# A gated dense layer that multiplies twice out of the PSUM bank instead of casting, with the kernel's step lists set anew

## The chip, the cores and the metric

The kernel runs on one core of one Trainium2 chip. The metric is the device time of one execution in microseconds. The engines go by the profile's names: PE (TensorE, matrix multiplications; PEld is its weight loading), DVE (VectorE), ACT (ScalarE), POOL (GpSimd) and SP (SyncE, which here only issues DMAs).

## What is computed

The input x has the shape (8, 512, 256) in float32. Four layers follow, each with a normalisation ahead and a residual addition behind.

```python
x = x + sparse_attention(layernorm(x))     # 16 heads, the 60% "sparsest" queries kept
x = x + ffn(layernorm(x))                  # block top-k ReLU layer
x = x + gated(layernorm(x))                # gated linear attention, then a dense SwiGLU layer
x = x + ffn(layernorm(x))                  # the same block top-k layer and weights again

# ffn: hidden 1024 = 16 blocks of 64; the router keeps the 4 best blocks of each token
h = relu(where(mask, x @ w1.T + b1, 0));  y = h @ w2.T + b2
# gated: axes swapped, so 8 recurrence steps over 512 "batch" rows
S = a_t * S + outer(k_t, v_t);  o_t = q_t @ S
x = x + (layernorm_per_head(o) * silu(xb @ wog.T + bog)) @ wo.T
n = rmsnorm(x)
x = x + (silu(n @ w_gate.T) * (n @ w_up.T)) @ w_down.T      # hidden 1024
```

## The kernel before

Every float32 product on TensorE is made of three passes over rounded parts: a value v is kept as a high part (v rounded to the fp32r format) and a low part (v minus the high part, rounded too), and high·high, high·low and low·high are added in PSUM. So each activation that goes into a matrix product has to be split: one instruction writes the high part, a later one the low part.

The attention fills about the first third of the time, and the change does not touch it. Behind it, all work is cut into *steps* with short names, and one list orders them for all engines: each engine walks the list and does its own part of a step, in the list's order, waiting on semaphores where it needs another engine's result. There are three lists. START is walked once: it holds the attention's projection and first block top-k layer in eight groups of 512 tokens, then the first two blocks of the gated layer. MERGED is the body of a loop of five turns, i = 2 to 6; a turn works on several of the eight blocks at once (the next block's projections and recurrence, this block's end of the recurrence, the last block's dense layer and second block top-k layer). CLOSE is walked once behind it. `run` walks them.

The names of steps:

- p0, p1 (projection of a group into slot 0 or 1): mask, T (transposition, high and low part), wo, x (addition).
- f0, f1 (block top-k layer in slot 0 or 1): ln (normalisation), T, rt (router on TensorE), lg (choice of the blocks on DVE), m0c and m1c (the first two hidden blocks' products), mk (mask), m0 to m7 (hidden block; ACT writes the ReLU's high part, DVE the low part at L1773), d0 to d7 (its product with w2, which waits for the low part), end (residual).
- z (gated layer's entry): ln, rms, T, o0 to o8 (projections k, q, v, gates), y (copy of the residual); og (output gate); rec0 to rec7 (recurrence: products on DVE at L1700, head sums on TensorE, weighting at L1718 and reduction at L1720 on DVE, decay on GpSimd at L1509).
- o: mean, ln, T, wo, rms (end of the gated attention); o.x is the hand-over: GpSimd adds the gated layer's output y to the residual x (`hand_over`, L1525), e.x the same for the last block (`last_over`, L1530).
- g (dense layer of a block; e for the last block): T, m0 to m7 (gate product on TensorE, SiLU on ACT into a buffer hf), u0 to u7 (up product on TensorE, then `gated` on DVE, then `low_h` on GpSimd), d0 to d7 (product with w_down), end.
- wt0 to wt12: splitting of the late weights; init0, init1: memsets; pads: zeros.

The dense layer's hidden block m goes as follows. TensorE computes the gate and the up product into two banks; there is one bank for the up product, so u(m+1) waits for the semaphore pd, which tells that the bank was read. `gated` (L1776 to 1786) multiplies hf by the bank in place (L1780, raises pd), waits that d(m−2) has read the buffers h (dm), and casts hf to the rounded high part (L1786, raises hh). `low_h` on GpSimd (L1531 to 1536) waits for hh and subtracts the high part from hf (raises hl); `down` on TensorE (L1961) waits for hl.

```python
        def gated(j, m, s=1, S=G):
            eng.wait_ge(S["silu"], NM * j + m + 1)
            eng.wait_ge(S["up"], NM * j + m + 1)
            buf = hf[s][m % 2][:, :]
            v.tensor_tensor(buf, ps[:, RING[s] + 1, :], buf, ALU.mult).then_inc(S["pd"], 1)
            if m >= 2:
                eng.wait_ge(S["dm"], NM * j + m - 1)
            elif s == 0:
                eng.wait_ge(LS["xy"], 1)
            eng.wait_ge(S["pd"], NM * j + m + 1)
            v.tensor_copy(h[s][m % 2][0][:, :], buf).then_inc(S["hh"], 1)
```

Of the kernel before, what the change touches and what calls it, by code (L numbers as in the profile page):

```python
# [5 lines left out]
ALU = mybir.AluOpType  # L6
# [10 lines left out]
NT = L // P  # L17
# [28 lines left out]
NM = HID // P  # L46
# [1062 lines left out]
def merged(a, b, places):  # L1109

    out, n = [], 0
    for k, name in enumerate(a):
        while n < len(b) and places[n] <= k:
# [12 lines left out]
START = ["p0.mask", "p1.mask", "p0.T", "p1.T", "init0", "p0.wo", "p1.wo", "p0.x", "f0.ln", "f0.T", "f0.rt",  # L1126
# [80 lines left out]
def block_part(nc, dram, sb, ps, sem, const):  # L1207
# [232 lines left out]
    def pool(eng):  # L1440
# [77 lines left out]
        def hand_over(i):  # L1518
# [3 lines left out]
            else:  # L1522
                eng.wait_ge(x_out, 32 * (i + 1))
            eng.wait_ge(x_in, 32 * (i + 1))
            g.tensor_tensor(x[1][:, :, :], x[0][:, :, :], y[:, :, :], ALU.add).then_inc(G["xy"], 1)  # L1525

        def last_over(i):

# [672 lines left out]
```

## Time and profile before

| what | value |
|---|---|
| median of three runs | 1591.77 us (1589.9 to 1596.35) |
| profiled execution, own time | 1595.34 us |
| its span, from first to last instruction | 1593.6 us |
| PE busy | 1484.4 us, 93% of the span |
| DVE busy | 1103.1 us, 69% |
| ACT busy | 665.2 us, 42% |
| POOL busy | 550.3 us, 35% |
| mean granted clock of TensorE | 0.971 |

Busy time counts an engine's own instructions; waiting, semaphores and issuing of DMAs are not in it. The granted clock is a share of TensorE's full 2.4 GHz; in any stretch it is at one of two levels, 1.2 or 2.4 GHz. A line number such as L1780 is the line of the kernel before; in a helper that many steps call, all of them share one line.

### The profile page before, as it was taken

The page shows a single profiled execution, that of the slowest core. Times are in us where ns is not written, and L with a number is a line of the kernel's source. Part 1 is how long each engine was busy: PE and PEld are TensorE (multiplying, and loading weights), DVE is VectorE, ACT ScalarE, POOL GpSimd, SP SyncE. Part 2 cuts the span into 40 slices and gives each one's busy share as a digit, 9 for nine tenths or more (in the row PEclk, how much of TensorE's full clock was granted, in tenths as well). Part 3 has the DMA queues.
Part 4 walks back from the last instruction along what each step waited for, and adds up shares of the span by engine and source line. Part 5 has one row for each costly group of instructions (what it writes and reads, how often), then busy time and mean ns, then how long its engine had stood idle before and what let it go on. Part 6 is the DMA issues. An engine that isn't in the chain of part 4 may idle for free.

```text
span 1593.6 us, 25605 instructions
## 1 busy us (share of the span) xinstructions
PE 1484.4 (93%) x8904; PEld 1060.6 (67%) x8904; DVE 1103.1 (69%) x2111; ACT 665.2 (42%) x970; POOL 550.3 (35%) x696
## 2 busy tenths in 40 slices
PE   8889999999997789999988899999999999999898
PEld 7434344434332368888867587878778787878787
DVE  6777887887878755555666777767676767767542
ACT  1567767767664522223234232424334243432211
POOL 6345544546531023214320433323222332322420
PEclk9899999999997889999999999999999999999999
DMA  4323223223221211100110100001010010100001
GB/s 130 88 58 76 60 57 74 63 59 70 47 57 35 91 45 40 54 27 28 35 41 14 27 1 23 19 1 39 0 39 0 13 26 0 39 0 14 14 1 27
DMA packets 56414, 61.04 MB, mean 38 GB/s; under 512 B 15733, under 2 KB 41637, under 8 KB 56349
## 3 DMA queue, kind: packets, MB, share of 16 engines
q1 hardware_dynamic: 42653, 43.89, 10.4%
q0 software_dynamic: 13408, 16.29, 4.8%
q8 instruction: 40, 0.66, 0.2%
q14 instruction: 25, 0.20, 0.0%
q10 hardware_dynamic: 288, 0.00, 0.0%
HBM read 25.51 MB, written 8.90 MB: 22 GB/s over the span
## 4 chain that ended last, share of the span: by engine, by line
PE 48%; issue 22%; DVE 13%; POOL 9%; ACT 5%; DMA 2%; SPq 1%; POOLq 0%; DVEq 0%; ACTq 0%
PE ps L1933 11%; PE ps L1961 8%; PE ps L922 6%; PE ps L935 6%; PE ps L908 3%; POOL h L1536 3%; PE ps L865 3%; DVE mc L613 3%; POOL kT L1509 2%; PE ps L1944 2%; PE ps L877 2%; PE ps L1973 2%; PE ps L1919 1%; ACT pT0b L797 1%; DVE oT_b L1720 1%
## 5 line engine op out<-in xcount | busy, mean ns | idle before, releaser
L613 DVE TENSOR_REDUCE mc<-ps 128x2 f32<-128x1024 f32 x256 | 302.8, 1219 | 52.1 <-PE ps L908 51.9
L1961 PE MATMUL ps<-w_hi,h 128*128 128x256 f32 x1024 | 218.2, 297 | 12.2 <-DVE h L1773 12.2
L1840 ACT ACTIVATE h<-ps 128x512 fp32r<-128x512 f32 x128 | 75.5, 598 | 320.5 <-PE ps L1991 320.4
L349 POOL DMA_DIRECT2D k_st<-k_hi x256 | 124.0, 490 | 188.5 <-PE ps L922 110.3
L1961 PEld LDWEIGHTS ps<-w_hi,h 128*128 128x128 f32 x1024 | 165.5, 188 | 18.8 <-DVE h L1773 17.9
L1773 DVE SCALAR_TENSOR_TENSOR h<-ps,h 128x512 fp32r<-128x512 f32 x128 | 87.1, 689 | 127.8 <-ACT h L1840 125.0
L1933 PE MATMUL ps<-xT_b,w_hi 128*128 128x512 f32 x512 | 171.1, 415 | 0.0
L1536 POOL TENSOR_TENSOR h<-hf,h 128x512 fp32r<-128x512 f32 x56 | 72.4, 1293 | 249.7 <-DVE h L1786 249.7
L922 PE MATMUL ps<-q_st,k_st 64*128 64x512 f32 x512 | 126.1, 490 | 23.3 <-ACT pT0b L797 7.8
L1961 PE MATMUL ps<-w_lo,h 128*128 128x256 f32 x512 | 142.9, 279 | 0.0
L922 PEld LDWEIGHTS ps<-q_st,k_st 64*128 64x128 f32 x512 | 49.3, 190 | 138.0 <-ACT pT1b L797 36.8
L1509 POOL TENSOR_TENSOR kT<-kT,aT 128x128 f32<-128x128 f32 (+6 forms) x56 | 72.0, 1285 | 172.1 <-DVE pr L1700 98.6
L908 PE MATMUL ps<-k_st,q_st 48*128 48x512 f32 x512 | 109.4, 447 | 22.8 <-DVE mc L613 9.8
L1933 PEld LDWEIGHTS ps<-xT_b,w_hi 128*128 128x128 f32 x512 | 91.2, 191 | 17.9 <-issue 2.7
L1933 PE MATMUL ps<-xT_b,w_lo 128*128 128x512 f32 x256 | 102.3, 400 | 0.0
L1961 PE MATMUL ps<-w_down_b_hi,h 128*128 128x256 f32 x512 | 102.1, 284 | 0.0
L1961 PEld LDWEIGHTS ps<-w_lo,h 128*128 128x128 f32 x512 | 96.2, 188 | 2.5
L908 PEld LDWEIGHTS ps<-k_st,q_st 48*128 48x128 f32 x512 | 48.6, 188 | 72.2 <-DVE mc L613 36.6
L1933 PE MATMUL ps<-xT_b,w_gate_b_hi 128*128 128x512 f32 x256 | 83.3, 407 | 3.7 <-DVE xT_b L1627 3.1
L1961 PEld LDWEIGHTS ps<-w_down_b_hi,h 128*128 128x128 f32 x512 | 82.5, 188 | 4.5 <-POOL h L1536 2.8
L797 ACT ACTIVATE pT0a<-ps 128x1024 f32<-128x1024 f32 x64 | 65.5, 1023 | 41.2 <-PE ps L922 39.5
L797 ACT ACTIVATE pT1b<-ps 128x1024 f32<-128x1024 f32 x64 | 65.5, 1023 | 39.5 <-PE ps L922 39.4
(270 smaller groups left out, 3422.2 us busy)
## 6 DMA issues: line engine op xcount, KB each, us to landing
q_st<-q_hi SPq DMA_DIRECT2D x256, 32.0 KB, 2.1
k_st<-k_hi POOLq DMA_DIRECT2D x256, 32.0 KB, 1.9
q_st<-q_lo SPq DMA_DIRECT2D x128, 32.0 KB, 2.0
k_st<-k_lo POOLq DMA_DIRECT2D x128, 32.0 KB, 1.9
x<-in_x_dram SPq DMA_DIRECT2D x8, 512.0 KB, 4.0
x_dram<-x SPq DMA_DIRECT2D x8, 512.0 KB, 2.9
yn<-x_dram SPq DMA_DIRECT2D x16, 256.0 KB, 3.9
x<-x_dram SPq DMA_DIRECT2D x16, 256.0 KB, 3.7
```

The costliest lines, as they stand in the source:

```text
L349: eng.dma_start((q_st, k_st)[which][par][64 * e + DH * r:64 * e + DH * r + DH, j, :].bitcast(F32), src[(2 * j + e) * DH:(2 * j + e + 1) * ...
L613: v.tensor_reduce(mc[par][:, qt, 2 * HU + j:MC:NPAIR], ps[:, at:at + 2, :], AX_X, ALU.max).then_inc(max_done, 1)
L797: a.activation(pT[p % 2][half][:, :, :], ps[:, at:at + 2, :], ACT.Exp).then_inc(exp_done, 1)
L908: last = t_.matmul(bank[2 * odd + e][:, :], q_st[par][64 * e:64 * e + 3 * DH, j, qt * P:(qt + 1) * P], k_st[par][64 * e:64 * e + 3 * DH, j ...
L922: last = t_.matmul(bank[pair_at(u, half) + e][:, :], k_st[par][64 * e:64 * e + 64, j, kt * P:(kt + 1) * P], q_st[par][64 * e:64 * e + 64, ...
L935: last = t_.matmul(o_bank[at:at + OR, :], vz[g][:, kt, HG * gr + q, :], pT[p % 2][q // 2][:, q % 2, :], start=kt == 0, stop=kt == NT - 1, ...
L1509: g.tensor_tensor(keys, keys, decay, ALU.mult).then_inc(R["kd"], 1)
L1536: g.tensor_tensor(lo[:, :], hf[s][m % 2][:, :], hi[:, :].bitcast(F32), ALU.subtract).then_inc(S["hl"], 1)
L1773: v.scalar_tensor_tensor(lo[:, :], ps[:, RING[s] + m % 2, :], 0.0, hi[:, :].bitcast(F32), ALU.max, ALU.subtract).then_inc(F[s]["hl"], 1)
L1840: a.activation(h[s][m % 2][0][:, :], ps[:, RING[s] + m % 2, :], ACT.Relu).then_inc(F[s]["relu"], 1)
L1933: last = t_.matmul(ps[:, bank, :], ws[a][:, c, m * P:(m + 1) * P], xT[s][k][:, c, :], start=n == 0, stop=close and n == NC * len(PASSES) - 1)
L1961: last = t_.matmul(ps[:, ACC[s] + t // 2, (t % 2) * D:(t % 2 + 1) * D], h[s][m % 2][a][:, t * P:(t + 1) * P], ws[k][:, m, :], start=m == 0 ...
```

## The change

It has three parts. First, `gated` reads the bank twice: the wait for dm (or, in the last block, for the hand-over) comes first, then a product of bank and hf goes straight into the rounded high part (raises hh), and after a wait for that, the same product at full precision goes into hf (raises pd). There is no cast. `low_h` waits for pd instead of hh. Second, the hand-over's addition is split into two halves of two token tiles each, and the semaphore is raised behind the second. Third, all three lists have a new order, with the same steps.

```diff
@@ hand_over (L1525)
-            g.tensor_tensor(x[1][:, :, :], x[0][:, :, :], y[:, :, :], ALU.add).then_inc(G["xy"], 1)
+            for t in (0, NT // 2):
+                part = slice(t, t + NT // 2)
+                last = g.tensor_tensor(x[1][:, part, :], x[0][:, part, :], y[:, part, :], ALU.add)
+            last.then_inc(G["xy"], 1)
@@ parts of GpSimd
-            parts[f"e.u{m}"] = lambda j, m=m: low_h(0, 0, m, LS, "hh")
+            parts[f"e.u{m}"] = lambda j, m=m: low_h(0, 0, m, LS, "pd")
-            parts[f"g.u{m}"] = lambda j, m=m: low_h(j, 1, m, G, "hh")
+            parts[f"g.u{m}"] = lambda j, m=m: low_h(j, 1, m, G, "pd")
@@ gated (L1776)
-            buf = hf[s][m % 2][:, :]
-            v.tensor_tensor(buf, ps[:, RING[s] + 1, :], buf, ALU.mult).then_inc(S["pd"], 1)
             if m >= 2:
                 eng.wait_ge(S["dm"], NM * j + m - 1)
             elif s == 0:
                 eng.wait_ge(LS["xy"], 1)
-            eng.wait_ge(S["pd"], NM * j + m + 1)
-            v.tensor_copy(h[s][m % 2][0][:, :], buf).then_inc(S["hh"], 1)
+            buf = hf[s][m % 2][:, :]
+            product = lambda out: v.tensor_tensor(out, ps[:, RING[s] + 1, :], buf, ALU.mult)
+            product(h[s][m % 2][0][:, :]).then_inc(S["hh"], 1)
+            eng.wait_ge(S["hh"], NM * j + m + 1)
+            product(buf).then_inc(S["pd"], 1)
@@ MERGED, the loop's body
-MERGED = ["g.T", "rec7", "g.m0", "g.u0", "o.x", "g.m1", "g.u1", "g.d0", "g.m2", "g.u2", "o.mean", "g.d1", "z.y",
-          "o.ln", "g.m3", "g.u3", "g.d2", "g.m4", "o.T", "g.u4", "g.d3", "g.m5", "z.ln", "g.u5", "g.d4", "o.wo",
-          "g.m6", "z.rms", "g.u6", "g.d5", "z.T", "g.m7", "g.u7", "z.o0", "g.d6", "g.d7", "g.end", "z.o1",
-          "z.o2", "f1.ln", "z.o3", "z.o4", "z.o5", "f1.T", "z.o6", "z.o7", "f1.rt", "z.o8", "f1.lg", "og",
-          "f1.m0c", "f1.m1c", "f1.mk", "rec0", "rec1", "f1.m0", "f1.m1", "rec2", "f1.d0", "rec3", "f1.m2",
-          "f1.d1", "rec4", "f1.m3", "f1.d2", "f1.m4", "rec5", "f1.d3", "f1.m5", "f1.d4", "f1.m6", "f1.d5",
-          "rec6", "f1.m7", "f1.d6", "o.rms", "f1.d7", "f1.end"]
+MERGED = ["g.T", "rec7", "g.m0", "g.u0", "o.x", "g.m1", "g.u1", "g.d0", "g.m2", "g.u2", "o.mean", "z.y", "o.ln",
+          "g.d1", "g.m3", "g.u3", "g.d2", "g.m4", "o.T", "g.u4", "g.d3", "g.m5", "z.ln", "g.u5", "o.wo", "g.d4",
+          "g.m6", "g.u6", "z.rms", "g.d5", "g.m7", "g.u7", "z.T", "g.d6", "g.d7", "z.o0", "g.end", "f1.ln",
+          "z.o1", "z.o2", "z.o3", "z.o4", "f1.T", "z.o5", "z.o6", "z.o7", "f1.rt", "z.o8", "f1.lg", "og",
+          "f1.m0c", "f1.m1c", "f1.mk", "rec0", "rec1", "f1.m0", "rec2", "f1.m1", "f1.d0", "rec3", "f1.m2",
+          "f1.d1", "rec4", "f1.m3", "f1.d2", "f1.m4", "rec5", "f1.d3", "f1.m5", "rec6", "f1.d4", "f1.m6",
+          "f1.d5", "f1.m7", "o.rms", "f1.d6", "f1.d7", "f1.end"]
@@ START, its beginning
-START = ["p0.mask", "p1.mask", "p0.T", "p1.T", "init0", "p0.wo", "p1.wo", "p0.x", "f0.ln", "f0.T", "f0.rt",
-         "f0.lg", "init1", "f0.m0c", "f0.mk", "f0.m1c", "f0.m0", "f0.m1", "p1.x", "f0.d0", "f1.ln", "f0.m2",
-         "wt0", "f0.d1", "f0.m3", "f1.T", "f0.d2", "f0.m4", "f1.rt", "f0.d3", "f0.m5", "f1.lg", "f0.d4",
...
-         "p0.mask", "f1.m1", "f1.d0", "wt2", "f1.m2", "f1.d1", "f1.m3", "p0.T", "f1.d2", "f1.m4", "p0.wo",
+START = ["p0.mask", "p1.mask", "p0.T", "p1.T", "p0.wo", "p1.wo", "init0", "p0.x", "f0.ln", "f0.T", "f0.rt",
+         "f0.lg", "f0.m0c", "f0.mk", "f0.m1c", "p1.x", "wt0", "f0.m0", "f0.m1", "init1", "f0.d0", "f1.ln",
+         "f0.m2", "f0.d1", "f0.m3", "f0.d2", "f0.m4", "f1.T", "f0.d3", "f0.m5", "f0.d4", "f1.rt", "f1.lg",
...
+         "f1.d0", "p0.mask", "f1.m2", "f1.d1", "f1.m3", "p0.T", "f1.d2", "f1.m4", "p0.wo", "p0.x", "f0.ln",
@@ START, from the first block's recurrence on
-         "z.o5", "z.o6", "z.o7", "z.o8", "rec0", "f1.m1", "f1.d0", "rec1", "rec2", "rec3", "f1.m2", "rec4",
-         "f1.d1", "rec5", "f1.m3", "f1.d2", "z.y", "rec6", "rec7", "f1.m4", "f1.d3", "o.mean", "o.ln", "f1.m5",
...
-         "rec0", "g.u0", "g.m1", "rec1", "o.x", "g.u1", "g.d0", "rec2", "g.m2", "rec3", "rec4", "rec5", "rec6",
+         "z.o7", "z.o8", "rec0", "f1.m1", "rec1", "rec2", "f1.d0", "rec3", "rec4", "rec5", "f1.m2", "f1.d1",
+         "z.y", "rec6", "rec7", "f1.m3", "f1.d2", "o.mean", "o.ln", "f1.m4", "f1.d3", "f1.m5", "o.T", "z.ln",
...
+         "z.o3", "z.o4", "o.rms", "f1.d7", "f1.end", "g.T", "z.o5", "g.m0", "g.u0", "g.m1", "z.o6", "o.x",
+         "g.u1", "z.o7", "z.o8", "g.d0", "rec0", "rec1", "rec2", "rec3", "rec4", "g.m2", "rec5", "rec6", "g.u2",
@@ CLOSE, where the last block takes over
-         "g.m7", "o.x", "g.u7", "z.y", "o.wo", "g.d6", "g.d7", "e.rms", "e.gT", "e.x", "g.end", "e.m0", "e.u0",
-         "e.m1", "e.u1", "e.d0", "f1.ln", "e.m2", "e.u2", "e.d1", "f1.T", "e.m3", "e.u3", "f1.rt", "f1.lg",
+         "g.d5", "z.y", "g.m7", "o.wo", "o.x", "e.rms", "g.u7", "e.gT", "g.d6", "g.d7", "e.x", "e.m0", "g.end",
+         "e.u0", "e.m1", "e.u1", "e.d0", "e.m2", "f1.ln", "e.u2", "e.d1", "f1.T", "e.m3", "e.u3", "f1.rt",
```

## Rows read from the trace of the kernel before

**Rows 1.** Busy us of each engine (share of the span) and instructions, from the page.

```profile
PE 1484.4 (93%) x8904; PEld 1060.6 (67%) x8904; DVE 1103.1 (69%) x2111; ACT 665.2 (42%) x970; POOL 550.3 (35%) x696
```

**Rows 2.** Windows: length, busy PE, PEld, DVE, ACT, POOL; clock, DMA share, GB/s.

```profile
608.00:790.00 182.00, 180.10 (x1216) 155.66 (x1217) 106.41 (x307) 48.58 (x84) 55.76 (x36) 1.00 0.12 37
...
1170.50:1264.70 94.20, 91.81 (x530) 76.88 (x529) 66.14 (x136) 33.03 (x54) 28.37 (x21) 0.98 0.06 17
1264.70:1357.30 92.60, 90.20 (x530) 75.25 (x529) 65.98 (x136) 32.97 (x54) 28.35 (x21) 1.00 0.07 17
...
1226.00:1230.00 4.00, 4.00 (x21) 3.96 (x21) 2.55 (x19) 1.41 (x2) 0.00 (x0) 0.57 0.00 0
```

**Rows 3.** DVE groups, 870 to 1594 us: count, busy us, mean ns, idle before.

```profile
L1780 DVE TENSOR_TENSOR hf<-ps,hf 128x512 f32<-128x512 f32 x56 | 38.6, 690 | 43.6 <-PE ps L1933 42.8 <-ACT hf L1862 0.8
L1786 DVE CAST h<-hf 128x512 fp32r<-128x512 f32 x56 | 30.1, 537 | 4.8
```

**Rows 4.** Timeline, head of the fourth turn: start us, us, engine, line, operation [idle before].

```profile
1268.87 0.69 DVE L1780 TENSOR_TENSOR hf<-ps,hf 128x512 f32<-128x512 f32 x1
...
1269.60 0.43 DVE L1786 CAST h<-hf 128x512 fp32r<-128x512 f32 x1
...
1270.00 0.63 PE L1933 MATMUL ps<-xT_b,w_up_b_hi 128*128 128x512 f32 x2
1270.11 1.29 POOL L1536 TENSOR_TENSOR h<-hf,h 128x512 fp32r<-128x512 f32 x1 [17.39 <-DVE h L1786]
...
1271.36 2.41 POOL L1525 TENSOR_TENSOR x<-x,y 128x1024 f32<-128x1024 f32 x1
...
1271.46 0.39 PE L1961 MATMUL ps<-w_down_b_hi,h 128*128 128x256 f32 x1
...
1272.40 1.65 DVE L1786 CAST h<-hf 128x512 fp32r<-128x512 f32 x1
...
1272.96 0.63 PE L1933 MATMUL ps<-xT_b,w_gate_b_hi 128*128 128x512 f32 x2
```

**Rows 5.** Timeline of the same turn, z.rms to g.u7.

```profile
1295.71 1.14 DVE L1616 TENSOR_SCALAR tok<-yn,rinv 128x256 f32<-128x256 f32 x4
...
1298.50 1.04 PE L1919 MATMUL ps<-ident,tok 128*128 128x128 f32 x8
...
1302.43 0.69 DVE L1780 TENSOR_TENSOR hf<-ps,hf 128x512 f32<-128x512 f32 x1 [1.17 <-PE ps L1933]
...
1303.73 1.29 POOL L1536 TENSOR_TENSOR h<-hf,h 128x512 fp32r<-128x512 f32 x1 [3.80 <-DVE h L1786]
```

**Rows 6.** Timeline of PE: the turn's three waits (in brackets) at f1.rt, f1.d0, f1.d7.

```profile
1317.28 0.51 PE L1973 MATMUL ps<-w_r,xT_b 128*128 128x32 f32 x3 [0.82 <-DVE xT_b L1627]
...
1328.46 0.39 PE L1961 MATMUL ps<-w_hi,h 128*128 128x256 f32 x1 [0.70 <-DVE h L1773]
...
1353.94 0.39 PE L1961 MATMUL ps<-w_hi,h 128*128 128x256 f32 x1 [0.78 <-DVE h L1773]
```

**Rows 7.** Timeline of DVE: the reduction of rec6.

```profile
1351.27 1.80 DVE L1720 TENSOR_REDUCE oT_b<-w 128x128 f32<-128x896 f32 x1
```

**Rows 8.** Timeline: a DVE product out of PSUM while POOL works.

```profile
1331.73 0.68 DVE L1718 TENSOR_TENSOR w<-ps,vT 128x512 f32<-128x512 f32 x1
...
1331.89 1.57 POOL L1509 TENSOR_TENSOR kT<-kT,aT 128x640 f32<-128x640 f32 x1 [0.94 <-DVE pr L1700]
```

**Rows 9.** Timeline of the opening: init1, and PE's wait ahead of f1.d1.

```profile
571.73 1.74 DVE L1564 MEMSET maskT<- 1x512 bf16 x3 [0.16 <-DVE maskT L1562]
...
608.53 0.39 PE L1961 MATMUL ps<-w_hi,h 128*128 128x256 f32 x1 [1.18 <-DVE h L1773]
```

**Rows 10.** Timeline of the close: e.x on POOL, e.rms on DVE, e.gT on PE.

```profile
1489.37 2.34 POOL L1530 TENSOR_TENSOR x<-x,y 128x1024 f32<-128x1024 f32 x1
...
1489.76 2.89 DVE L1616 TENSOR_SCALAR tok<-y,rinv 128x256 f32<-128x256 f32 x4
...
1492.70 1.97 PE L1919 MATMUL ps<-ident,tok 128*128 128x128 f32 x8 [3.37 <-DVE tok L1616]
```

More of the change, by code:

```diff
@@ L1168 @@
 BEFORE = list(counted(START))
-MERGED = ["g.T", "rec7", "g.m0", "g.u0", "o.x", "g.m1", "g.u1", "g.d0", "g.m2", "g.u2", "o.mean", "g.d1", "z.y",
[6 rows of a table removed]
-CLOSE = ["g.T", "rec7", "g.m0", "g.u0", "g.m1", "g.u1", "o.mean", "g.d0", "o.ln", "g.m2", "g.u2", "g.d1",
-         "g.m3", "g.u3", "o.T", "g.d2", "g.m4", "g.u4", "g.d3", "g.m5", "g.u5", "g.d4", "g.m6", "g.u6", "g.d5",
-         "g.m7", "o.x", "g.u7", "z.y", "o.wo", "g.d6", "g.d7", "e.rms", "e.gT", "e.x", "g.end", "e.m0", "e.u0",
[7 rows of a table removed]
+MERGED = ["g.T", "rec7", "g.m0", "g.u0", "o.x", "g.m1", "g.u1", "g.d0", "g.m2", "g.u2", "o.mean", "z.y", "o.ln",
[6 rows of a table added]
+CLOSE = ["g.T", "rec7", "g.m0", "g.u0", "g.m1", "g.u1", "g.d0", "g.m2", "g.u2", "g.d1", "g.m3", "g.u3",
+         "o.mean", "o.ln", "g.d2", "g.m4", "g.u4", "g.d3", "g.m5", "g.u5", "g.d4", "g.m6", "g.u6", "o.T",
+         "g.d5", "z.y", "g.m7", "o.wo", "o.x", "e.rms", "g.u7", "e.gT", "g.d6", "g.d7", "e.x", "e.m0", "g.end",
[7 rows of a table added]
 Z_NEXT = Z_START[1:] + steps("z.o", NOUT) + ["og"] + steps("rec", T8)[:CUT]
```

61 rows, old and new, of tables (CLOSE, START) are left out of this document.

## The prediction

> **What bounds the kernel now.** I read the page's busy times first. TensorE is busy for 1484.4 of 1593.6 us and VectorE for 1103.1 [rows 1]: the end is set by TensorE's instructions and by the 109 us in which it has none, and VectorE matters only where TensorE waits for it. Next the windows by stage [rows 2]. The attention, about the first third, is not touched by the diff. In 608–790 us TensorE lacks 1.9 of 182 us. One turn of the loop takes 92.60 us with 90.20 us of TensorE and 65.98 us of VectorE; so 2.4 us of idle TensorE is all that a new order can win in a turn. The same turn took 94.20 us another time; in it lies a stretch with a granted clock of 0.57, TensorE busy all through, that is the 1.2 GHz level of its two instead of 2.4. Two of the five turns are of that kind: 2 × 1.6 us more that could go, though nothing in the diff says that it will.
>
> Third, who ends TensorE's idle time in a turn [rows 6]. There are three waits: 0.82 us for the low half of the transposed tokens (the router, f1.rt), 0.70 us ahead of f1.d0 and 0.78 us ahead of f1.d7, both for the low half of a hidden block (L1773); together 2.30 of the 2.4. None of them is a wait for the dense layers' product or cast.
>
> **The arithmetic.** The edit stands at 64 steps, 56 with hf and 8 with w. A product takes 690 ns, an undisturbed cast 0.43 us, but the casts' mean is 537 [rows 3, 4]: a few of them lie under a long GpSimd instruction, as the one of 1.65 us that begins inside L1525's 2.41 us [rows 4]. A step costs VectorE 2 × 0.69 = 1.38 instead of 0.69 + 0.43 = 1.12 us: +0.26 by the undisturbed cast, +0.15 by the mean, −0.96 against the cast of 1.65 us. Is the second product held up by GpSimd too? An instruction of the same kind, one PSUM and one SBUF operand, took 0.68 us with GpSimd's L1509 running in most of it [rows 8]; I take 0.69 throughout. Over 64 steps that is 64 × 0.26 = +17 us of VectorE at most, about 3 us in a turn: 69 of 92.6, so not a bound by itself.
>
> Here a rule speaks against the change: the Trainium skill, "VectorE: DVE Perf Modes", section "Rules for kernel authors", advises to accept the slow rate from PSUM or to copy to SBUF first where several operations follow. By it the cast out of SBUF is the right second step, and the change costs the 17 us just given on VectorE. The Trainium skill's "SBUF — State Buffer", section "Who interferes with whom", speaks for it: casts may take the port pair shared with GpSimd and then wait for it in full, an instruction with one SBUF operand doesn't contend. The long cast and the undisturbed L1718 [rows 4, 8] agree with the second; neither moves the sum, since both prices lie beside TensorE's work.
>
> What lies on the path is later results. The up bank is released (pd) one product and one small wait later: 0.04 + 0.69 = +0.73 us (the cast began 0.04 after the product's end). GpSimd's low_h starts after two products instead of product and cast: +0.26. In the steady order d(m−1) and m(m+1) stand between up m and up m+1: about 1.5 us each (u1, d0 and m2 begin at 1270.00, 1271.46 and 1272.96 [rows 4]), against two products and two hand-offs of together 1.5–1.6. So it is hidden, with some 1.4 us left. The cover lacks at the head: between u0 and u1 stands only m1. u1 began at 1270.00; now it can at 1268.87 + 0.69 + 0.04 + 0.69 and a hand-off of 0.06 (low_h began 0.08 after its cast) = 1270.35: **+0.35**. d0 then falls due with its own data, low_h's end at 1271.40 + 0.26 = 1271.66 against u1's end at about 1271.7: nothing more. The wait for dm(m−2) moves ahead of the first product. Behind it are queued both products, and behind them u(m+1); but d(m−2) stands ahead of m(m) in all three lists, so TensorE has done it before it computes the up that the product needs: 0. For the last block the moved wait is for LS.xy (GpSimd's e.x), which stands ahead of e.m0 in the list: 0, up to a microsecond if e.x is late. The hand-over in two halves is one more instruction, same bytes, 2.41 us [rows 4] plus one start: off the path, −0.1 to +0.2; I take 0. SP's load of the next x waits for its last half, as it waited for the whole.
>
> **The loop's list, ×5.** (a) z.rms now stands behind g.u6. Its four scalings (1.14 us [rows 5]) run out of SBUF, at the moment at which GpSimd subtracts u6's low half (1.29). The like case in the close took 2.89 instead of 1.14 under L1530 [rows 10]. z.T comes after u7, so most of it is hidden: +0.1, between 0 and 0.4. (b) Between u7 and d7 stood z.o0 and d6; now z.T (1.04 us [rows 5]) and d6. d7's data: u7's product began at 1302.43 and low_h ended at 1305.02 [rows 5], a chain of 2.6, now 2.85; cover about 0.9 of the 1.04, and 1.4. **+0.55**, between 0.3 and 0.8. (c) f1.T is followed by z.o5 to z.o7 before f1.rt, instead of z.o6 and z.o7: 1.4 us more cover for a wait of 0.82, **−0.82**. (d) rec6 stands two steps earlier. The low half for f1.d7 (0.69) could begin only after rec6's reduction, 1.80 us from 1351.27 [rows 7], and TensorE began at 1353.94; now other products follow that reduction: **−0.78**, and 0 if the wait only moves to d6. (e) f1.d0's 0.70 us stays: it waits for f1.m0's low half, and rec0 and rec1 stand ahead of that as before. Sum per turn +0.35 + 0.1 + 0.55 − 0.82 − 0.78 = −0.6; ×5 = **−3**; bounds −1.6 to +1 a turn. The low stretches follow from where TensorE idles ahead of them; with the waits moved I let half of the 3.2 us go: **−1.5** (0 to −3).
>
> **The opening.** init1's memsets, 1.74 us and its neighbours, some 2.5 together (first row of [rows 9]), ran while TensorE computed f0.m1c; now they stand between f0.m1's low half and f1.ln. f1.ln, and behind it f0.m2's low half, come 1 to 2.5 us later, and f1.T no longer fills in ahead of d2: **+2.0**. p0.mask no longer stands ahead of f1.m1's low half: the wait of 1.18 us ahead of f1.d1 [rows 9] goes, **−1.2**. Of the 1.9 us that TensorE lacks in the later groups [rows 2], the new order takes perhaps half: −0.8 (0 to −1.9). init0 and the moved weight splits have TensorE work over them: 0. **The two blocks before the loop:** recurrence chains of seven links between VectorE, TensorE and GpSimd; rec4 and rec5 come one or two steps earlier, f1.d7 leaves as filler; the hand-over no longer falls into the second chain: **−0.6**, between −3 and +2.
>
> **The close.** e.rms ran under L1530: 2.89 instead of 1.14, and TensorE waited 3.37 us for it [rows 10]. Now e.x stands behind e.gT, and e.rms ahead of u7. VectorE's gain is 1.75, but d6 and d7 leave as filler for the wait, and come after e.gT as filler for the next: −0.9 there, +0.5 in the last block (u1's head wait as in the loop): **−0.4**.
>
> **Sum** −3 − 1.5 + 2.0 − 1.2 − 0.8 − 0.6 − 0.4 = −5.5, say −5. The profiled execution took 1595.34 us (span 1593.6 and 1.74 around it), 3.6 over the median of 1591.77. So some 1590 for such an execution, **1587** as a median. A measurement of this kernel tells about 0.5% (8 us) from no change, so 1584 to 1599.7 counts as the same.
>
> **Rivals.** *A, larger gain:* the new list leaves none of the loop's three waits and the low stretches go with them: 5 × 2.3 + 3.2, and the opening's +2 is hidden: 1591.8 − 16 = 1576. For it: each wait ends in one late VectorE instruction [rows 6, 7], and the order around each was altered; against it: b and e, and TensorE's 97% in a turn [rows 2]. *B, slower:* the bank held 0.73 us longer becomes the pace. Place: every u(m+1) behind pd(m). It decides from the point at which VectorE begins the first product over 1.4 us after up m has ended; reductions and scalings of 1.1 to 2.0 us stand among the products. If 20 of the 56 pairs wait the full 0.73, +14.6 − 5: 1601. Against it: before L1780 VectorE stood idle for 43.6 us, 42.8 of them ended by TensorE [rows 3]; it waits for the up and is not behind it. *C, the edit changes nothing:* VectorE's work is longer and stays covered, the waits change place, 1592. For it: 66 of 92.6 us busy [rows 2].
>
> **How the numbers follow.** Forecast 0.55 (own range 1580 to 1594), A 0.22, B 0.13, C 0.10. Faster by over 0.5% (below 1584): a quarter of the forecast and nearly all of A, 0.34. Slower (above 1599.7): most of B, 0.11. Within: 0.55. The range runs to A's and B's near halves: 1573 to 1600.
>
> **What would show it.** Two products of 0.69 us and no cast, the second not longer where GpSimd runs; u1 waiting 0.3 us for L1780's successor at a turn's head; a wait of about 0.5 ahead of g.d7; no wait ahead of f1.rt and f1.d7, 0.7 still ahead of f1.d0; an undisturbed turn of 92.0 us; a longer wait near 583 us; e.rms in 1.1 us. It is wrong if other g.u steps wait for the bank (B), or if a turn goes below 91 us (A).

## The result, and the profile after

Over twenty executions each, the changed kernel takes 1589.19 us in the median (1586.02 to 1594.28) against 1596.62 us (1589.74 to 1602.51) of the kernel before: a ratio of 0.9957, with an interval of 0.9943 to 0.997. That is 0.43%, some 7 us, inside the 0.5% that the prediction counted as the same and on the side that it forecast (1587 against 1591.77, or 0.30%). The profiled execution has a span of 1584.3 us, 9.3 less than before. The busy times, as in [rows 1]:

```profile
PE 1478.7 (93%) x8904; PEld 1056.7 (67%) x8904; DVE 1110.3 (70%) x2111; ACT 665.7 (42%) x970; POOL 551.7 (35%) x703
```

VectorE has 7 us more to do, GpSimd seven instructions more (the halves). The stages of the kernel after, in the columns of [rows 2]: START from TensorE's first transposition on, two of the five turns, and the close to the end.

```profile
545.16:979.91 434.75, 405.80 (x2476) 340.52 (x2477) 273.93 (x676) 126.25 (x212) 127.86 (x103) 0.97 0.12 36
...
1163.67:1255.55 91.88, 90.57 (x530) 75.16 (x529) 67.72 (x135) 32.98 (x53) 28.36 (x22) 1.00 0.07 17
1255.55:1347.46 91.91, 90.59 (x530) 75.21 (x529) 67.75 (x135) 32.99 (x53) 28.40 (x22) 1.00 0.06 17
...
1439.35:1584.30 144.95, 133.87 (x806) 113.44 (x804) 68.49 (x155) 32.57 (x58) 33.37 (x24) 0.98 0.06 15
```

The same stages before: START and the close (the turns are in [rows 2]).

```profile
548.19:981.91 433.72, 406.98 (x2476) 339.98 (x2477) 276.30 (x676) 126.01 (x212) 126.61 (x102) 0.96 0.12 37
...
1448.06:1593.60 145.54, 134.16 (x806) 113.82 (x804) 67.33 (x155) 32.63 (x58) 33.27 (x23) 0.97 0.06 15
```

So the 9.3 us of the two profiled executions lie here: 3.0 ahead of START (548.19 to 545.16; the attention is not touched, and START begins at 545.2 to 550.8 us in the fourteen kernels profiled here), +1.0 in START, −6.7 in the loop (466.15 to 459.44), −0.6 in the close. All five turns now take 91.9 us at the upper clock; before, three took 92.6 and two, with a stretch at 1.2 GHz, 94.2.

TensorE now waits ahead of u1 (0.18), z.T (0.15), d7 (0.28) and f1.d0 (0.48) in each turn, and no more ahead of f1.rt and f1.d7, where [rows 6] had 0.82 and 0.78. The timeline of the fourth turn after, in the columns of [rows 4]; the line numbers are now those of the kernel after, where L1787 is the product, L1539 low_h, L1965 the products with w_down and w2, and L1776 the low half that f1.d0 waits for:

```profile
1261.58 0.69 DVE L1787 TENSOR_TENSOR h<-ps,hf 128x512 fp32r<-128x512 f32 x1
...
1262.31 0.69 DVE L1787 TENSOR_TENSOR hf<-ps,hf 128x512 f32<-128x512 f32 x1
...
1263.06 0.73 PE L1937 MATMUL ps<-xT_b,w_up_b_hi 128*128 128x512 f32 x2 [0.18 <-DVE hf L1787]
...
1297.51 0.39 PE L1965 MATMUL ps<-w_down_b_hi,h 128*128 128x256 f32 x1 [0.28 <-POOL h L1539]
...
1321.25 0.38 PE L1965 MATMUL ps<-w_hi,h 128*128 128x256 f32 x1 [0.48 <-DVE h L1776]
```

### The profile page after: what moved, and what is told of

Its sections match the earlier page's. It is cut to its first block, busy times and chain, and to the rows that moved or that the text cites. A ratio compares the mean times of both kernels' runs of the same rounds, so it can differ in the third digit from the quotient of the medians.

```text
span 1584.3 us, 25564 instructions
## 1 busy us (share of the span) xinstructions
PE 1478.7 (93%) x8904; PEld 1056.7 (67%) x8904; DVE 1110.3 (70%) x2111; ACT 665.7 (42%) x970; POOL 551.7 (35%) x703
## 4 chain that ended last, share of the span: by engine, by line
PE 52%; issue 19%; DVE 12%; POOL 8%; ACT 5%; DMA 1%; SPq 1%; POOLq 0%; DVEq 0%; ACTq 0%
PE ps L1937 15%; PE ps L1965 9%; PE ps L935 5%; PE ps L922 5%; PE ps L908 3%; DVE mc L613 3%; POOL h L1539 3%; PE ps L865 3%; POOL kT L1509 2%; PE ps L1948 2%; PE ps L877 2%; PE ps L1923 2%; PE ps L1977 1%; ACT pT0b L797 1%; SPq L349 1%
## 5 line engine op out<-in xcount | busy, mean ns | idle before, releaser
L1965 PE MATMUL ps<-w_hi,h 128*128 128x256 f32 x1024 | 219.4, 298 | 7.1 <-DVE h L1776 7.0
L1965 PEld LDWEIGHTS ps<-w_hi,h 128*128 128x128 f32 x1024 | 166.1, 189 | 14.4 <-DVE h L1776 12.2
L1776 DVE SCALAR_TENSOR_TENSOR h<-ps,h 128x512 fp32r<-128x512 f32 x128 | 87.5, 690 | 123.6 <-ACT h L1844 120.2
L1539 POOL TENSOR_TENSOR h<-hf,h 128x512 fp32r<-128x512 f32 x56 | 72.5, 1294 | 262.6 <-DVE hf L1787 262.6
L1965 PE MATMUL ps<-w_lo,h 128*128 128x256 f32 x512 | 143.2, 280 | 0.0
L1965 PE MATMUL ps<-w_down_b_hi,h 128*128 128x256 f32 x512 | 102.9, 285 | 1.4 <-POOL h L1539 1.4
L1965 PEld LDWEIGHTS ps<-w_lo,h 128*128 128x128 f32 x512 | 96.6, 189 | 3.7 <-issue 0.9
L1866 ACT ACTIVATE hf<-ps 128x512 f32<-128x512 f32 x56 | 33.5, 598 | 130.1 <-PE ps L1937 129.4
L1965 PEld LDWEIGHTS ps<-w_down_b_hi,h 128*128 128x128 f32 x512 | 83.2, 189 | 4.9 <-POOL h L1539 2.6
L1937 PE MATMUL ps<-xT_b,w_up_b_hi 128*128 128x512 f32 x256 | 82.4, 403 | 2.4 <-DVE hf L1787 2.1
```

What stands on the lines that cost most here:

```text
L1539: g.tensor_tensor(lo[:, :], hf[s][m % 2][:, :], hi[:, :].bitcast(F32), ALU.subtract).then_inc(S["hl"], 1)
L1776: v.scalar_tensor_tensor(lo[:, :], ps[:, RING[s] + m % 2, :], 0.0, hi[:, :].bitcast(F32), ALU.max, ALU.subtract).then_inc(F[s]["hl"], 1)
L1937: last = t_.matmul(ps[:, bank, :], ws[a][:, c, m * P:(m + 1) * P], xT[s][k][:, c, :], start=n == 0, stop=close and n == NC * len(PASSES) - 1)
L1965: last = t_.matmul(ps[:, ACC[s] + t // 2, (t % 2) * D:(t % 2 + 1) * D], h[s][m % 2][a][:, t * P:(t + 1) * P], ws[k][:, m, :], start=m == 0 ...
```

## The experiments

**Products alone, lists alone.** The two parts were separated first. Both kernels keep the hand-over in one piece; in e1, GpSimd's low_h waits for pd, as in the change.

```diff
# e1_products_only, against before
-            buf = hf[s][m % 2][:, :]
-            v.tensor_tensor(buf, ps[:, RING[s] + 1, :], buf, ALU.mult).then_inc(S["pd"], 1)
...
-            eng.wait_ge(S["pd"], NM * j + m + 1)
-            v.tensor_copy(h[s][m % 2][0][:, :], buf).then_inc(S["hh"], 1)
+            buf = hf[s][m % 2][:, :]
+            product = lambda out: v.tensor_tensor(out, ps[:, RING[s] + 1, :], buf, ALU.mult)
+            product(h[s][m % 2][0][:, :]).then_inc(S["hh"], 1)
+            eng.wait_ge(S["hh"], NM * j + m + 1)
+            product(buf).then_inc(S["pd"], 1)
# e2_lists_only, against before
-START = [before's], MERGED = [before's], CLOSE = [before's]
+START = [after's], MERGED = [after's], CLOSE = [after's]
```

> The kernel before with the two products in place of product and cast; its lists and its hand-over in one piece stay. Theory 1 (the lists bring the whole gain, the second product costs a little where a wait has no cover): an undisturbed turn goes from 92.60 to about 93.0 us (u1 waits 0.2 to 0.35, d7 about 0.1, the three waits of 0.82, 0.70 and 0.78 stay), the median is 1 to 3 us above before. Theory 2 (the cast under GpSimd was on the path, so that the products bring the gain): the turn is at or below 92.3 us and the median 2 us or more below before.

> The kernel after with product and cast as before, and the hand-over in one piece; only the lists are new. Theory 1: without the second product the waits ahead of u1 (0.18) and d7 (0.28) go, an undisturbed turn is 91.4 to 91.6 us (after: 91.9), the median is 1 to 3 us below the changed kernel's. Theory 2 (the new lists need the products): casts fall under GpSimd's work, the turn is 91.9 us or more, the median at or above the changed kernel's.

Windows of a turn: e1 (an undisturbed one and one with a lower clock), then e2.

```profile
1073.38:1166.62 93.24, 90.48 (x528) 75.31 (x529) 66.82 (x135) 32.95 (x53) 28.29 (x21) 1.00 0.06 17
1166.62:1261.38 94.76, 92.01 (x528) 76.86 (x529) 66.87 (x135) 32.96 (x53) 28.31 (x21) 0.98 0.07 17
```

```profile
1169.81:1261.11 91.30, 90.11 (x527) 75.15 (x529) 66.88 (x135) 32.99 (x53) 28.30 (x21) 1.00 0.07 17
```

| undisturbed turn, us | product and cast | two products |
|---|---|---|
| lists of before | 92.60 | 93.24 |
| lists of after | 91.30 | 91.90 |

The two parts add up without touching each other: the lists give 1.3 us a turn, the second product costs 0.6 of it again. The medians agree: products alone 1.0041 of before (1.0022 to 1.006), lists alone 0.9897 (0.9877 to 0.9918). Theory 1 holds in the main, with two misses. The wait ahead of d7 stays with the cast (0.27 in e2). And the products cost the whole kernel more than the 1 to 3 us expected: 6.5 us by e1's ratio, 9.6 by the ratios of e2 and of the changed kernel, while five turns make 3. START and the close pay too. There, in the kernel after, TensorE waits for the bank ahead of u3, u5 and the last block's u1; in e2 and before, it waits for it ahead of no u step at all:

```profile
901.51 0.50 PE L1937 MATMUL ps<-xT_b,w_up_b_hi 128*128 128x512 f32 x1 [0.69 <-DVE hf L1787]
...
1465.28 0.50 PE L1937 MATMUL ps<-xT_b,w_up_b_hi 128*128 128x512 f32 x1 [0.37 <-DVE hf L1787]
...
1492.74 0.50 PE L1937 MATMUL ps<-xT_b,w_up_b_hi 128*128 128x512 f32 x1 [0.28 <-DVE w L1787]
```

Comparing TensorE's steps one by one, products and cast in the new lists, the 0.60 us of a turn are +0.35 at u1, +0.11 at o.T and +0.18 at z.T; the rest cancels.

**The list START.**

```diff
# e5_start_before, against after
-START = [after's]
+START = [before's]
# e4_init1_back, against after
-         "f0.lg", "f0.m0c", "f0.mk", "f0.m1c", "p1.x", "wt0", "f0.m0", "f0.m1", "init1", "f0.d0", "f1.ln",
+         "f0.lg", "init1", "f0.m0c", "f0.mk", "f0.m1c", "p1.x", "wt0", "f0.m0", "f0.m1", "f0.d0", "f1.ln",
```

> The kernel after with the list START of before. Theory (START's new order cost about 1.6 us in the groups and gave 0.6 in the two blocks): the turns stay at 91.9 us, START takes about 433.7 us instead of 434.75, with the wait of 1.9 ahead of f0.d2 gone and 1.2 ahead of f1.d1 back; the median is about 1 us below the changed kernel's. Rival (START gained under equal clock): 1 to 3 us above the changed kernel's.

> The kernel after with init1 back ahead of f0.m0c in START. Theory (the memsets between f0.m1's low half and f1.ln made the wait of 1.87 ahead of f0.d2): the wait goes or falls below 0.5, and f0.d7 of the first group ends 1.5 to 2 us earlier against the start of p0.T. Rival (the wait comes from f1.T, which no longer fills in ahead of d2): it stays above 1.2.

With before's START the turns stay at 91.9 us and the stage takes 434.21 us instead of 434.75, with 29.5 us of it at 1.2 GHz in either; the median is 1587.37, a ratio of 0.9934 (0.9913 to 0.9956) to before, against 0.9957 of the changed kernel, with intervals that overlap. By the medians the two lists can't be told apart. By parts the profiles show what the theory had, in one execution each. The opening and the groups, up to the first z.o0, take 250.15 us with the new order and 248.57 with the old one; the two blocks behind take 184.60 and 185.64 (the new order first, then the old):

```profile
545.16:795.31 250.15, 239.94 (x1564) 206.37 (x1565) 143.61 (x438) 64.11 (x110) 78.39 (x64) 0.96 0.16 50
795.31:979.91 184.60, 165.86 (x913) 134.14 (x913) 130.32 (x239) 62.14 (x102) 49.47 (x39) 0.97 0.06 18
```

```profile
547.98:796.55 248.57, 239.04 (x1543) 205.84 (x1565) 146.11 (x438) 63.72 (x110) 77.26 (x64) 0.96 0.16 50
796.55:982.19 185.64, 166.21 (x906) 133.29 (x913) 131.13 (x239) 62.10 (x102) 49.70 (x39) 0.97 0.07 18
```

A large piece of the first part is the wait ahead of f0.d2. After, on TensorE:

```profile
581.62 0.38 PE L1965 MATMUL ps<-w_hi,h 128*128 128x256 f32 x1 [1.87 <-DVE h L1776]
```

With init1 back it is gone, and f0.d2 begins 3.04 us behind f0.d1 instead of 5.26. So the memsets made it, and not f1.T's new place.

**The second product doubled.** The cost in dispute of rival B, raised on purpose.

```diff
# e6_third_product, against after
-            product(h[s][m % 2][0][:, :]).then_inc(S["hh"], 1)
-            eng.wait_ge(S["hh"], NM * j + m + 1)
+            for n in range(2):
+                product(h[s][m % 2][0][:, :]).then_inc(S["hh"], 1)
+                eng.wait_ge(S["hh"], 2 * NM * j + 2 * m + n + 1)
```

> The kernel after with the first product made twice, so that the bank is released 0.73 us later once more. Theory (1.4 us of cover between up m and up m+1, so only the steps without it wait): u1 and d7 wait about 0.73 longer each, a turn goes from 91.9 to 93.4 us, up to 94 with one more step; the other u steps wait under 0.2. Rival B of the prediction (the bank's release is the pace): each of the eight u steps waits 0.5 or more, a turn of 95.5 us or more.

```profile
1174.03:1269.61 95.58, 90.91 (x528) 75.08 (x529) 73.19 (x143) 32.83 (x53) 28.41 (x22) 1.00 0.06 16
```

```profile
1277.85 0.50 PE L1938 MATMUL ps<-xT_b,w_up_b_hi 128*128 128x512 f32 x1 [0.91 <-DVE hf L1787]
...
1290.76 0.50 PE L1938 MATMUL ps<-xT_b,w_gate_b_hi 128*128 128x512 f32 x1 [0.56 <-ACT hf L1867]
...
1311.84 0.33 PE L1924 MATMUL ps<-ident,tok 128*128 128x128 f32 x1 [1.13 <-DVE tok L1619]
...
1315.23 0.39 PE L1966 MATMUL ps<-w_down_b_hi,h 128*128 128x256 f32 x1 [0.90 <-POOL h L1539]
```

The turn took 95.58 us: neither the 93.4 to 94 of the theory nor, in its mechanism, rival B, though the number is B's. The waits ahead of u1 and d7 grew by 0.73 and 0.62, as the theory put it. But of the other u steps only u4 waits (0.24); what is new are waits for other things that VectorE does later: the SiLU's buffer ahead of g.m4 (0.56), and z.T, behind z.rms (1.13 instead of 0.15). A cover of 1.4 us for the bank says nothing of the cover of the neighbours on the same engine: VectorE had 5.5 us more to do in a turn, and 3.7 of them came out.

**The router's wait, and the clock.** Which of the loop's moves took the wait ahead of f1.rt away, and with it the stretches at the lower clock?

```diff
# e7_wait_back, against after
-          "z.o1", "z.o2", "z.o3", "z.o4", "f1.T", "z.o5", "z.o6", "z.o7", "f1.rt", "z.o8", "f1.lg", "og",
+          "z.o1", "z.o2", "z.o3", "z.o4", "z.o5", "f1.T", "z.o6", "z.o7", "f1.rt", "z.o8", "f1.lg", "og",
# e10_router_cover, against before
-          "z.o2", "f1.ln", "z.o3", "z.o4", "z.o5", "f1.T", "z.o6", "z.o7", "f1.rt", "z.o8", "f1.lg", "og",
+          "z.o2", "f1.ln", "z.o3", "z.o4", "f1.T", "z.o5", "z.o6", "z.o7", "f1.rt", "z.o8", "f1.lg", "og",
# e11_rec6_early, against before
-          "f1.d1", "rec4", "f1.m3", "f1.d2", "f1.m4", "rec5", "f1.d3", "f1.m5", "f1.d4", "f1.m6", "f1.d5",
-          "rec6", "f1.m7", "f1.d6", "o.rms", "f1.d7", "f1.end"]
+          "f1.d1", "rec4", "f1.m3", "f1.d2", "f1.m4", "rec5", "f1.d3", "f1.m5", "rec6", "f1.d4", "f1.m6",
+          "f1.d5", "f1.m7", "f1.d6", "o.rms", "f1.d7", "f1.end"]
```

> The kernel after with one step moved back in the loop: z.o5 ahead of f1.T, so that only z.o6 and z.o7 stand between f1.T and f1.rt. Theory (the fall of the clock in the loop follows the idle time ahead of the router): the wait of 0.8 returns, an undisturbed turn is 92.6 to 92.8 us, and one or more of the five turns show a stretch at 1.2 GHz some 3 us behind f1.rt and take 1.6 us longer. Rival (the fall hangs on something else that the lists changed): the wait returns, all five turns stay at 2.4 GHz.

> The kernel before with one exchange in the loop: f1.T ahead of z.o5, so that z.o5 to z.o7 stand between f1.T and f1.rt. Theory of the prediction, step c (z.o5 is 1.4 us more cover): the wait of 0.82 ahead of f1.rt goes and nothing comes for it, an undisturbed turn is 91.8 us. Rival (the chain runs from g.d7 by g.end and f1.ln to the low half, 12.1 us in the kernel before, and only what TensorE does between g.d7 and f1.rt as a whole covers it; the exchange adds nothing to that): TensorE waits ahead of f1.T instead, the turn stays at 92.4 to 92.7 us. On the clock: if the idle time just ahead of f1.rt is what the fall at 1.2 GHz follows, it is gone from all five turns.

> The kernel before with one move in the loop: rec6 ahead of f1.d4, as the new list has it. Theory (step d: the reduction of rec6 held up f1.m7's low half): the wait of 0.78 ahead of f1.d7 goes, an undisturbed turn is 91.8 us. Rival: the wait comes back ahead of f1.d5 or f1.d6, the turn stays above 92.3. On the clock: the waits ahead of f1.rt and f1.d0 stay; if the fall follows them, one to three of the five turns have it still.

e7 missed: with z.o5 moved back no wait returns, and the turn stays at 91.9 us. e10 says why. Two waits of its turn on TensorE, and its windows (a turn, and a piece of another turn behind f1.rt):

```profile
1311.90 0.33 PE L1919 MATMUL ps<-ident,tok 128*128 128x128 f32 x1 [0.46 <-DVE tok L1603]
...
1316.35 0.28 PE L1973 MATMUL ps<-w_r,xT_b 128*128 128x32 f32 x1 [0.32 <-DVE xT_b L1627]
```

```profile
1261.94:1354.55 92.61, 90.25 (x531) 75.24 (x529) 65.98 (x135) 33.05 (x53) 28.32 (x21) 1.00 0.07 17
1225.30:1228.30 3.00, 3.00 (x16) 3.00 (x16) 2.14 (x17) 1.20 (x1) 0.00 (x0) 0.50 0.00 0
```

The exchange alone only splits the wait: 0.46 ahead of f1.T and 0.32 ahead of f1.rt, 0.78 together, the turn as before. The chain from the start of g.d7 by the residual, the normalisation and the low half takes 12.1 us in the kernel before and in e10 (12.5 in e7), and only the *sum* of TensorE's steps between g.d7 and f1.rt covers it. The new list adds one: z.o0, which stood ahead of g.d6. In e7 it is still there: the low half ends at 1313.06 (1311.77 + 1.29), f1.rt begins at 1313.12. The kernel e12 below puts other steps there, with z.o0 in its old place, and the wait is gone as well.

```profile
1311.77 1.29 DVE L1630 SCALAR_TENSOR_TENSOR xT_b<-ps,xT_b 128x512 fp32r<-128x512 f32 x2
```

The chain could also be made shorter, which no run tried. Some 2 us of it are one instruction on VectorE that is held up ahead of the low half: the split of the gates (gT). In the kernel before its subtraction took 2.76 us, beside GpSimd's addition of a bias, and 0.69 in START's first block, where GpSimd does nothing at that time; in the kernel after it takes 0.69, and the cast ahead of it 2.42 instead of 0.42. In the kernel before:

```profile
1312.85 2.50 POOL L1490 TENSOR_TENSOR x<-x,b_all 128x1024 f32<-128x1024 f32 x1 [1.50 <-DVE tok L1603]
1313.14 2.76 DVE L1691 TENSOR_TENSOR gT<-w,gT 64x512 fp32r<-64x512 f32 x1
```

ScalarE had written the high part by 1315.37, and the low half's second instruction takes 0.68. So without the hold-up the low half could have ended some 1.1 us earlier, by this estimate, which is more than the wait of 0.82.

e11 confirms the other move: 91.87 us, and f1.d7 waits no more. It also keeps the router's 0.82, and three of its five turns have a stretch at 1.2 GHz, one of them twice as long:

```profile
1074.25:1166.12 91.87, 90.25 (x530) 75.30 (x529) 65.88 (x135) 32.96 (x53) 28.33 (x21) 1.00 0.07 17
1166.12:1261.13 95.01, 93.39 (x530) 78.39 (x529) 66.06 (x135) 32.96 (x53) 28.31 (x21) 0.96 0.07 17
1222.00:1228.00 6.00, 6.00 (x28) 5.90 (x29) 3.21 (x21) 1.97 (x2) 0.00 (x0) 0.50 0.00 0
```

Over all profiles: where TensorE idles for 0.8 us in all ahead of f1.T and f1.rt (before, e1, e10, e11), 10 of 20 turns have such a stretch, beginning 1 to 3 us behind f1.rt. Where it doesn't (after and the nine other kernels), none of 50 has, not even with the 4.7 us of idle time in each turn of e6. So within a turn the fall goes with idle time at this place, not with idle time as such. Why it comes in half of these turns is open, and so is whether the router's narrow matmuls behind the wait have a part in it. START and the close have stretches at 1.2 GHz in every kernel, with the new lists too; they were not traced to a wait.

**Better loops.** Then two kernels from what stood so far, and one more.

```diff
# e8_cast_new_loop, against before (MERGED and CLOSE are after's)
-         "p0.mask", "f1.m1", "f1.d0", "wt2", "f1.m2", "f1.d1", "f1.m3", "p0.T", "f1.d2", "f1.m4", "p0.wo",
+         "f1.m1", "f1.d0", "p0.mask", "wt2", "f1.m2", "f1.d1", "f1.m3", "p0.T", "f1.d2", "f1.m4", "p0.wo",
# e9_zrms_early, against e8
-          "g.m6", "g.u6", "z.rms", "g.d5", "g.m7", "g.u7", "z.T", "g.d6", "g.d7", "z.o0", "g.end", "f1.ln",
+          "g.m6", "z.rms", "g.u6", "g.d5", "g.m7", "g.u7", "z.T", "g.d6", "g.d7", "z.o0", "g.end", "f1.ln",
# e12_og_ahead, against e8: MERGED is before's, but
-          "z.o2", "f1.ln", "z.o3", "z.o4", "z.o5", "f1.T", "z.o6", "z.o7", "f1.rt", "z.o8", "f1.lg", "og",
+          "z.o2", "f1.ln", "z.o3", "z.o4", "z.o5", "f1.T", "z.o6", "z.o7", "z.o8", "og", "f1.rt", "f1.lg",
...
+          (rec6 ahead of f1.d4, as in e11)
```

> The kernel before with the new lists MERGED and CLOSE, its own START but with p0.mask behind f1.m1 and f1.d0 in the first groups, product and cast and the hand-over as before. Theory (the loop's list brings the gain, the new START costs 1 to 1.6 us, the second product 0.6 us a turn): turns of 91.3 us as with the lists alone, no wait of 1.87 ahead of f0.d2, the wait of 1.18 ahead of f1.d1 gone; the median 1 to 3 us below that of the lists alone (1582.5), ratio to before 0.987 to 0.989. Rival (START's new order belongs to the gain): at or above the lists alone.

> The same kernel with z.rms ahead of g.u6 in the loop, as the list of before had it. Theory (d7's wait comes from z.rms: it stands behind u6's work, its first small scaling is held up by GpSimd's subtraction and u7's product by z.rms): the wait of 0.27 ahead of g.d7 goes, an undisturbed turn is 91.0 to 91.1 us instead of 91.3. Rival (the wait comes from the cover, z.T instead of z.o0, as the prediction had it): it stays at 0.27 and the turn at 91.3.

> The kernel e8_cast_new_loop with another loop: that of before with z.o8 and og ahead of f1.rt and rec6 ahead of f1.d4. z.o0 stays ahead of g.d6. Theory (cover between g.d7 and f1.rt takes the router's wait away, whichever step gives it; here without the price ahead of g.d7): no wait ahead of f1.rt, f1.d7 and g.d7, 0.1 to 0.4 ahead of f1.mk, 0.7 ahead of f1.d0; an undisturbed turn of 91.1 to 91.4 us, all five at 2.4 GHz, the median like that of e8 (1581) within 2 us. Rival (og moved ahead sends the wait on to f1.mk and the recurrence): 92 us or more.

Windows of a turn of e8 and of e12:

```profile
1250.71:1342.08 91.37, 90.15 (x527) 75.22 (x529) 66.88 (x135) 32.98 (x53) 28.26 (x21) 1.00 0.07 17
```

```profile
1256.27:1348.41 92.14, 90.64 (x530) 75.26 (x529) 66.07 (x135) 32.86 (x53) 28.32 (x21) 1.00 0.07 17
```

e8 takes 1581.18 us (1578.91 to 1585.45), 0.9901 of before (0.9879 to 0.9923), turns of 91.3 to 91.4. It beats both kernels. Against the lists alone (0.9897) the 1 to 3 us expected of its START can't be told from nothing, though the wait of 1.18 ahead of f1.d1 is gone as it should be. e9 has 0.9901 (0.988 to 0.9923) and a turn of 91.35: nothing won, and the wait ahead of g.d7 grew, from e8's (first) to e9's (second):

```profile
1292.10 0.39 PE L1960 MATMUL ps<-w_down_b_hi,h 128*128 128x256 f32 x1 [0.29 <-POOL h L1535]
```

```profile
1293.81 0.38 PE L1960 MATMUL ps<-w_down_b_hi,h 128*128 128x256 f32 x1 [0.47 <-POOL h L1535]
```

In e8 z.T begins 0.14 us later in the turn than in e9, for z.rms, and in e9 all of that comes out ahead of d7. So my theory of z.rms fell; its rival named the right cause (the cover), but not that the wait would grow: product, cast and subtraction behind u7 are a chain of 2.6 us in either kernel, and z.T and d6 cover less than that, wherever z.rms stands. In e12, where z.o0 stands ahead of d6 again, the wait is gone.

e12 missed too: 1587.21 us, 0.9932 (0.9908 to 0.9957), a turn of 92.14. There is no wait ahead of f1.rt, f1.d7 and g.d7 and no low clock in its five turns; but 0.26 ahead of z.o8 and 0.27 and 0.18 ahead of rec1 and rec2 are new, and the 0.70 ahead of f1.d0 stays. The rival was right in the main: f1.d0 begins no sooner in the turn than before (65.92 us behind its start against 65.62). The router comes 2.6 us later in the turn, VectorE's choice of the blocks 2.5, the recurrence's first product behind it 1.3, and the low half that f1.d0 waits for 0.3. The mask itself is not later.

**The hand-over in one piece.**

```diff
# e3_whole_handover, against after
-            for t in (0, NT // 2):
-                part = slice(t, t + NT // 2)
-                last = g.tensor_tensor(x[1][:, part, :], x[0][:, part, :], y[:, part, :], ALU.add)
-            last.then_inc(G["xy"], 1)
+            g.tensor_tensor(x[1][:, :, :], x[0][:, :, :], y[:, :, :], ALU.add).then_inc(G["xy"], 1)
```

> The kernel after with the hand-over's addition in one piece. Theory (it is off the path): the turns stay at 91.9 us within 0.1. Rival (a piece of 2.4 us holds VectorE's work up where halves let it in between): a turn is 0.2 us or more longer.

The turns take 91.89 to 91.93 us: the halves are worth nothing in the loop, as expected.

## Why the prediction was right, point by point

The number is right partly by luck: two terms missed by the same 1.6 us in opposite directions. The stretches at the lower clock gave 3.1 us, where 1.5 was put, and START, forecast at −0.6 in sum, took 1.0 more. What the prediction worked out step by step in the loop, the order and the head wait of u1, came out near what was put, with one reason wrong (c) and one term too many (b).

- **The products' price.** Two products of 0.69 us with and without GpSimd beside them, as taken. The spread of the first and the second product (minimum, median, maximum in ns):

```profile
L1787 DVE TENSOR_TENSOR h<-ps,hf x56: 681/691/694, 873.5 to 1482.7; 128x512 fp32r<-128x512 f32 x56
L1787 DVE TENSOR_TENSOR hf<-ps,hf x56: 691/691/693, 874.2 to 1483.4; 128x512 f32<-128x512 f32 x56
```

  The casts of 1.65 us are gone, and yet the time rises with the change (e1): they lay beside TensorE's work, as the prediction said. VectorE's 17 us at most were 7; the "about 3 us in a turn" should read 2.1 by its own sum (8 steps of 0.26), and 1.7 were measured. What the products cost on the path was sized too low: 5 × (0.35 + 0.26) + 0.5 = 3.6 us in the forecast's terms, 6.5 by e1. START's part was put at nothing, and it came to some 2 us in its two blocks, by the estimate below. The rule of the Trainium skill, "VectorE: DVE Perf Modes", section "Rules for kernel authors", that spoke against the change was borne out in its sign: e1 is 0.41% slower than before. The 0.84 us more of VectorE in e1's turn (66.82 against 65.98) are no bound; they come out at the steps that wait for it. The Trainium skill, "SBUF — State Buffer", section "Who interferes with whom", says of instructions with at most one operand in SBUF that they don't contend with GpSimd outside the 2-port modes; the prediction's sentence leaves this condition out. The two products agree; the cast, with one such operand too, took 1.65 us instead of 0.43 under one [rows 4].
- **u1 +0.35.** Exact: 0.35 from e2 to the kernel after, of which the trace shows 0.18 as a wait. The steady steps were hidden in the loop, as put; that o.T (+0.11) and z.T (+0.18) would pay was not seen.
- **(a) z.rms behind u6, +0.1.** Right in mechanism, though it is the small scaling ahead of the four that is held: 0.17 us in the kernel before, it takes just as long as GpSimd's subtraction, and z.T waits 0.15. As a price of the list it is nothing: with the cast, e8 and e9 take the same time, since z.T and d7 trade it.

```profile
1291.96 1.29 POOL L1539 TENSOR_TENSOR h<-hf,h 128x512 fp32r<-128x512 f32 x1 [4.07 <-DVE hf L1787]
...
1291.99 1.29 DVE L1616 TENSOR_SCALAR ve_b<-rinv 128x4 f32<-128x4 f32 x1
```

  The Trainium skill, "SBUF — State Buffer", section "Who interferes with whom", states that a scaling may take the ports shared with GpSimd, and that the later of the two then waits for the whole of the other; this pair of rows agrees.
- **(b) d7 +0.55.** The cause was right (e9), the size 0.28 ahead of d7 and 0.15 ahead of z.T. Its 0.26 for the second product was a term too much: with the cast (e2) d7 waits just as long, and the second product comes out at z.T.
- **(c) the router, −0.82.** The amount was right, the step's reason wrong: z.o5's exchange adds no cover (e10), z.o0 behind d7 does (e7). (b) and (c) are one trade.
- **(d) f1.d7, −0.78.** Right (e11: −0.73 to −0.78). **(e) f1.d0** keeps 0.48 of its 0.70, but begins no sooner in the turn (65.69 us behind its start against 65.62); so nothing was won there, as put.
- **The loop.** 91.9 us a turn against 92.0 forecast; −3.6 in five against −3. The low stretches: −3.1 in the profiled executions against −1.5; half was a choice without a mechanism, and the runs gave the place that the fall goes with (the idle time ahead of f1.rt).
- **The opening +2.0 and −1.2.** Both right (1.87; 1.18 gone). **The later groups −0.8: wrong.** The prediction took half of the missing 1.9 us without looking step by step, and 0.5 of these were the end of f1.d1's wait, which it had counted already. Four of the five small waits up to 791 us (0.32 to 0.45) went, but new ones came at p1.T (0.69 and 0.58), f1.T (0.57) and f0.rt (0.32), some +0.7 in sum.
- **The two blocks, −0.6.** −0.6 in the two profiles (185.21 to 184.60), but of three parts. The order gave 1.0 (e5, with the products in either kernel and 10.2 us at 1.2 GHz in either). One stretch at 1.2 GHz is 3.4 us shorter than before, by the turns some 1.55. The second product took about 2.0 back, an estimate: 185.64 of e5 against 185.21 − 1.55. The order's sign was right, and the last two parts had no place in the term. Not all of the order helped: rec1 waits 2.43 us now, where it waited 1.02.
- **The close, −0.4.** −0.6 in the windows, and −0.4 in TensorE's waits. e.rms takes 1.14 as put. The wait ahead of e.gT did not shrink, it grew from 3.37 to 3.81; but the wait of 1.56 ahead of e.m0 vanished. The two changed by −1.1 together against the −0.9 forecast. Against the +0.5 put for the last block's u1 stand 0.28 there, and 0.18 and 0.37 ahead of g.u1 and g.u5, which were not put.

```profile
1482.83 0.48 PE L1923 MATMUL ps<-ident,tok 128*128 128x128 f32 x1 [3.81 <-DVE tok L1619]
```

Of the rivals, A named the right three waits of a turn, but two of them went and u1 and d7 came; B is in the trace where the cover is thin (u1, and u3 and u5 outside the loop): by the prediction's own sign, other u steps that wait for the bank, it was wrong at two of them, though B did not become the pace. C was half true: more work on VectorE, little moved.

## What to carry to other kernels

Take a change of code and a change of order apart before judging either: here the order gave 1.0% and the code took 0.4 to 0.6% back, and the sum looked like a small success of both. To hide a chain, add up all the work between its first and last link on the waiting engine; exchanging two steps inside that stretch moves the wait and doesn't shorten it. Look in the chain, too, for a link that takes longer than elsewhere. And cover is spent by everything on an engine: an instruction added where 1.4 us are free comes out at the next step that had 0.1.

## What the runs showed of the hardware that was not expected

Idle time of 0.8 us ahead of the router was followed by a stretch at 1.2 instead of 2.4 GHz in 10 of 20 turns: nine of 3.4 us, each costing some 1.55 us more (94.15 against 92.60), and one of 6.8 us (3.1 more: 95.01 against 91.87). Meanwhile 4.7 us of idle time at other places of a turn cost no clock in five turns of e6. A wait of 0.8 us at that place thus cost some 1.7 us on average, by an estimate from these turns.
